# Row sums between the matmuls of the first feed-forward product, one matmul for two bounds, and the first normalisation and the stores on ScalarE

## The edit

The row sums of y squared, until now four fp32 matmuls in a row ahead of O, are issued one by one, each behind one of the four matmuls of one F1 tile. The bound of x joins the matmul that takes y's bounds, which moves from behind the third F1 tile to ahead of it. The first normalisation goes from VectorE (subtract, multiply) to ScalarE (scale and shift; GpSimd computes the shift in two more small operations). The stores are issued by ScalarE in place of SyncE. The orders on ScalarE, VectorE and GpSimd are rotated: the second half of hid_hi comes ahead of the second normalisation, the residual and its statistics are taken at the end of the step before, and one hid_lo pair lies between k and k*v.

```diff
@@ TensorE
+            def sum_rows(tts):
+                for tt in tts:
+                    last = nc.tensor.matmul(ps_s[:, tt:tt + 1], y_sqs[:, tt * P:(tt + 1) * P], ones_col[:, :],
+                                            start=True, stop=True)
+                    if tt == TT - 1:
+                        last.then_inc(s_sums, 1)
@@ O
-                pe.wait_ge(s_ysqs, c + 1)
-                pe.wait_ge(s_yq, c + 1)
-                for tt in range(TT):
-                    last = nc.tensor.matmul(ps_s[:, tt:tt + 1], ...)
-                last.then_inc(s_sums, 1)
+                if k < 2:
+                    pe.wait_ge(s_ysqs, c + 1)
+                    pe.wait_ge(s_yq, c + 1)
+                    sum_rows(range(TT))
@@ F1
+                    if sums_of is not None:
+                        pe.wait_ge(s_ysqs, sums_of + 1)
+                        pe.wait_ge(s_yq, sums_of + 1)
+                        if left > 3:
+                            pe.wait_ge(s_xtmp, sums_of + 3)
                     for dc in range(DC):
                         for n, xx in enumerate((x1_hi, x1_lo)):
                             last = nc.tensor.matmul(f1_bank[hc % NF], ...)
+                            if sums_of is not None:
+                                sum_rows((2 * dc + n,))
@@ sum_bounds
+                n = DC
+                if left > 4:
+                    pe.wait_ge(s_xsq, c + 3)
+                    n = DC + 1
-                nc.tensor.matmul(ps_bounds[:, 0:DC], ones_16[:, :], bounds_16[:, 0:DC], start=True,
+                nc.tensor.matmul(ps_bounds[:, 0:n], ones_16[:, :], bounds_16[:, 0:n], start=True,
@@ TensorE step
-                    F1(i + 1, left - 1, range(2, 3), True)
                     pe.wait_ge(s_ms, i + 2)
                     sum_bounds(i + 2, left)
+                    F1(i + 1, left - 1, range(2, 3), True)
                     mid = HC - 2 if left > 3 else HC // 2 + 1
-                    F1(i + 1, left - 1, range(3, mid), True)
+                    F1(i + 1, left - 1, range(3, mid - 1), True)
+                    F1(i + 1, left - 1, range(mid - 1, mid), True, sums_of=i + 2)
                     O(i + 2, 2, last_chunk=left == 3)
                     F1(i + 1, left - 1, range(mid, HC), True)
-                    if left > 4:
-                        pe.wait_ge(s_ms, i + 3)
-                        sum_xbound(i + 4)
@@ ScalarE
+            def norm1(c, b, j):
+                act.wait_ge(s_ushift, c)
+                act.wait_ge(s_stored[j], 16 * b + 16)
+                for tt in range(TT):
+                    nc.scalar.activation(res[j][:, tt, :], u[:, tt, :], ACT.Identity, bias=u_shift[:, tt:tt + 1],
+                                         scale=u_rstd[:, tt:tt + 1]).then_inc(s_x1, 1)
+            def store(c, j):
+                act.wait_ge(s_zout, TT * c + 2 * TT)
+                act.sem_inc(s_issued, 1)
+                act.dma_start(out_v[c], res[j][:, :, :]).then_inc(s_stored[j], 16)
+            def second_part(i, b, j, left):
+                hh(i, tile_groups(left)[1])
+                r_gates(i + 2, (j + 2) % CPB, (0,))
+                norm1(i + 1, b + (j + 1) // CPB, (j + 1) % CPB)
+                x1h_rows(i + 1, (j + 1) % CPB)
+                r_gates(i + 2, (j + 2) % CPB, (1,))
+                if left > 3:
+                    xh_rows(i + 3, (j + 3) % CPB)
@@ ScalarE step
                 if left > 2:
                     ysq(i + 2, (0,))
+                    if left > 4:
+                        xsq(i + 4, b + 1, j, looped=True)
                     ysq(i + 2, (1,))
                 if left > 3:
                     gelu(i + 1, range(0, 3))
                     yh(i + 2)
                     gelu(i + 1, range(3, HC - 2))
                     hh(i + 1, tile_groups(left - 1)[0])
-                    if left > 4:
-                        xsq(i + 4, b + 1, j)
                     gelu(i + 1, range(HC - 2, HC))
+                    second_part(i + 1, b + (j + 1) // CPB, (j + 1) % CPB, left - 1)
                     norm2(i, j)
...
+                if left > 1:
+                    store(i, j)
@@ VectorE
+            def first_part(i, b, j, left):
+                residual1(i + 1, (j + 1) % CPB, o_tok if left > 2 else o_last)
+                if left > 2:
+                    ustats(i + 1)
+                    kvs(i + 2, (j + 2) % CPB, 0, between=lambda: hl(i, pairs[0]))
...
@@ VectorE step (pairs now cover all eight tiles)
-                if left > 1:
-                    norm1(i + 1, b + (j + 1) // CPB, (j + 1) % CPB)
                 if left > 2:
-                    for part in pairs:
+                    for part in pairs[1:]:
                         hl(i, part)
                     x1l_rows(i + 1, (j + 1) % CPB)
-                    for part in singles:
-                        hl(i, part)
...
+                if left > 2:
+                    first_part(i + 1, b + (j + 1) // CPB, (j + 1) % CPB, left - 1)
```

More of the change, by code:

```diff
@@ L131, in postln_layer_kernel @@
         u_rstd = sb("u_rstd", [P, TT])
+        u_neg = sb("u_neg", [P, TT])
+        u_shift = sb("u_shift", [P, TT])
         res = [sb(f"res{n}", [P, TT, D]) for n in range(CPB)]
@@ L210, in postln_layer_kernel @@
         s_zst, s_zmv, s_zve, s_zrstd, s_zout = sem("zst_s"), sem("zmv_s"), sem("zve_s"), sem("zrstd_s"), sem("zout_s")
+        s_uneg, s_ushift = sem("uneg_s"), sem("ushift_s")
         s_zneg, s_zshift = sem("zneg_s"), sem("zshift_s")
@@ L242, in postln_layer_kernel @@
         ACT_TILES = [h for h in range(HC) if h not in POOL_TILES]
-        pairs = [slice(h, h + 2) for h in range(0, HC - 2, 2)]
-        singles = [slice(h, h + 1) for h in range(HC - 2, HC)]
+        pairs = [slice(h, h + 2) for h in range(0, HC, 2)]
         block = ctx.enter_context(nc.Block())
@@ L291, in step @@
                     transpose(x_t, x_st).then_inc(s_xt, 16)
-                if left > 1:
-                    sp.wait_ge(s_zout, TT * i + 2 * TT)
-                    sp.dma_start(out_v[i], res[j][:, :, :]).then_inc(s_stored[j], 16)
-                else:
+                if left == 1:
                     for half in (slice(0, 2), slice(2, TT)):
@@ L346, in R @@
                         last.then_inc(s_proj, 1)
+            def sum_rows(tts):
[4 more added lines that the diff above has]
+                        last.then_inc(s_sums, 1)
             def O(c, k, last_chunk=False):
                 dst = o_last if last_chunk else o_tok
-                pe.wait_ge(s_ysqs, c + 1)
-                pe.wait_ge(s_yq, c + 1)
-                for tt in range(TT):
-                    last = nc.tensor.matmul(ps_s[:, tt:tt + 1], y_sqs[:, tt * P:(tt + 1) * P], ones_col[:, :],
-                                            start=True, stop=True)
-                last.then_inc(s_sums, 1)
+                if k < 2:
+                    pe.wait_ge(s_ysqs, c + 1)
+                    pe.wait_ge(s_yq, c + 1)
+                    sum_rows(range(TT))
                 pe.wait_ge(s_yh, c + 1)
@@ L388, in T1, with F1 @@
                 transposes(ps_f[:, :, :], res[j], c).then_inc(s_t1, 1)
-            def F1(c, left, tiles=range(HC), moved=False, gates=2):
+            def F1(c, left, tiles=range(HC), moved=False, gates=2, sums_of=None):
                 if moved:
@@ L406, in F1 @@
                                                     stop=(dc == DC - 1 and n == 1))
-                    last.then_inc(s_f1, 1)
+                            if dc == DC - 1 and n == 1:
+                                last.then_inc(s_f1, 1)
+                            if sums_of is not None:
+                                sum_rows((2 * dc + n,))
             def sum_xbound(c):
@@ L634, in gelu, with xsq @@
                                          scale=f1_scale[:, hc:hc + 1]).then_inc(s_gelu, 1)
-            def xsq(c, b, j, first=False):
+            def xsq(c, b, j, first=False, looped=False):
                 act.wait_ge(s_x_in[j], 16 * b + 16)
-                if not first:
+                if looped:
+                    act.wait_ge(s_xbounds, CPB)
+                    act.wait_ge(s_bounds, c - 2)
+                elif not first:
                     act.wait_ge(s_xbounds, c)
@@ L758, in prologue, with step @@
                 act.wait_ge(s_ready, 1)
-                gelu(0)
-                take_alpha2_row()
+                gelu(0, range(0, HC - 2))
                 act.wait_ge(s_ready, 2)
                 hh(0, tile_groups(NCH)[0])
[L764 to L771, removed]
+                gelu(0, range(HC - 2, HC))
+                take_alpha2_row()
+                second_part(0, 0, 0, NCH)
+            def second_part(i, b, j, left):
[4 more added lines that the diff above has]
+                r_gates(i + 2, (j + 2) % CPB, (1,))
                 if left > 3:
                     xh_rows(i + 3, (j + 3) % CPB)
+            def step(i, b, j, left):
+                if left == 2:
+                    x1h(i + 1, 2)
                 if left > 2:
```

(60 more changed lines are left out.)

## The program it belongs to

```
r = sigmoid(x Wr^T);  k = x Wk^T;  v = x Wv^T
scale[t] = exp(t * log(sigmoid(decay)))
state = cumsum(k * v / clip(scale, 1e-10)) * scale
y = rmsnorm(r * state) * ln_w
x1 = layernorm(x + y Wo^T)
h = gelu(x1 bw1^T + b1)              # bw = alpha * sign(w), alpha = mean |w| of a row; H = 1024
out = layernorm(x1 + h bw2^T + b2)
```

## Where the time went without the edit

| what | value |
|---|---|
| median of the timed runs | 877.14 us |
| the profiled execution, time and span | 877.47 us, 875.6 us |
| mean granted clock of TensorE | 0.987 |
| busy: PE, DVE, ACT, POOL | 837.8, 792.4, 607.4, 307.4 us |
| F2 matmuls (L442), 1984 | 443.0 us |
| second normalisation on ScalarE (L648), 128 | 66.5 us, 601 ns each |
| transposing DMAs, issue to landing | 4.2 us |
| first normalisation on VectorE (L884), the four of one chunk from 452.10 us on | 1.37 us |
| hid_lo tiles on VectorE (L912): two single ones from 458.11 us; three pairs from 453.38 us | 1.41 us; 3.67 us |
| transposing DMAs issued from 458.40 us; weight load of F1 that follows | at 463.41 us |

### Its profile

How to read it: one execution, slowest core, us unless ns; L and a number is a source line. 1 busy time by engine, 2 the same in 40 slices (tenths; PEclk the granted TensorE clock), 3 DMA queues, 4 the chain that set the end, 5 groups by cost and what they waited for, 6 DMA issues and landing times.

```text
span 875.6 us, 16754 instructions
## 1 busy us (share of the span) xinstructions
PE 837.8 (96%) x5421; PEld 528.0 (60%) x5421; DVE 792.4 (91%) x1550; ACT 607.4 (69%) x856; POOL 307.4 (35%) x511
## 2 busy tenths in 40 slices
PE   6799999999999999999999999999999999999974
PEld 4456666566656556665656666665666566566653
DVE  3979999999999999999999999999999999999965
ACT  5897667766666776666777666677676667766645
POOL 4432233442333443333344333244423324432223
PEclk9989999999999999999999999999999999999988
DMA  8104545434544433554533355453345444333322
GB/s 232 34 25 73 121 98 112 106 71 98 120 108 107 107 89 74 113 120 96 120 96 92 75 120 120 96 120 93 75 95 120 114 102 111 92 73 84 73 49 73
DMA packets 165671, 85.24 MB, mean 97 GB/s; under 512 B 125968, under 2 KB 161296, under 8 KB 165648
## 3 DMA queue, kind: packets, MB, share of 16 engines
q1 hardware_dynamic: 158928, 67.65, 31.4%
q0 software_dynamic: 4608, 16.78, 9.7%
q10 hardware_dynamic: 2112, 0.53, 0.6%
HBM read 20.45 MB, written 16.78 MB: 43 GB/s over the span
## 4 chain that ended last, share of the span: by engine, by line
PE 50%; DVE 31%; issue 8%; ACT 6%; DMA 2%; POOL 1%; DVEq 1%; ACTq 0%; SPq 0%; POOLq 0%
PE ps_f L404 15%; PE ps_r L343 13%; DVE hid_lo L912 10%; DVE state L842 6%; PE ps_o L365 6%; PE ps_o L442 5%; PE ps_r L404 4%; DVE res L884 3%; DVE x_st L894 3%; PE ps_o L370 3%; DVE kvg L833 3%; PE ps_s L353 3%; DVE k_sb L828 2%; ACT hid L632 2%; DVE y L845 2%
## 5 line engine op out<-in xcount | busy, mean ns | idle before, releaser
L442 PE MATMUL ps_o<-w2T,hid_hi 128*128 128x256 f16 x992 | 221.7, 274 | 2.5 <-DVE hid_lo L912 1.2
L442 PE MATMUL ps_o<-w2T,hid_lo 128*128 128x256 f16 x992 | 221.3, 273 | 0.0
L343 PE MATMUL ps_r<-x_t,proj_hi 128*128 128x512 f16 x768 | 198.0, 380 | 2.4 <-DVE k_sb L828 1.8
L404 PE MATMUL ps_f<-x_t,w1T 128*128 128x512 f16 x768 | 181.7, 379 | 4.4 <-DMA x_t<-x_st 1.0
L1167 POOL TENSOR_TENSOR y_sqs<-y_sq 128x512 f32<-128x512 f32 x32 | 46.8, 1461 | 355.2 <-ACT y_sq L607 355.2
L912 DVE SCALAR_TENSOR_TENSOR hid_lo<-hid,hid_scale,hid_hi 128x1024 f16<-128x1024 f32 (+1 forms) x166 | 163.8, 1034 | 4.6 <-ACT hid_hi L654 4.0
L607 ACT ACTIVATE y_sq<-y 128x512 f32<-128x512 f32 x64 | 40.3, 630 | 181.0 <-DVE y L845 181.0
L632 ACT ACTIVATE hid<-ps_f,b1c,f_scale 128x512 f32<-128x512 f32 x192 | 138.3, 767 | 9.8 <-PE ps_f L404 9.3
L654 ACT ACTIVATE hid_hi<-hid,hid_scale 128x2048 f16<-128x2048 f32 (+1 forms) x72 | 128.3, 1784 | 0.3
L343 PEld LDWEIGHTS ps_r<-x_t,proj_hi 128*128 128x128 f16 x768 | 72.9, 98 | 89.1 <-issue 5.3
L404 PEld LDWEIGHTS ps_f<-x_t,w1T 128*128 128x128 f16 x768 | 72.2, 98 | 83.9 <-ACT hid L632 10.8
(11 more groups left out here) (167 smaller groups left out, 1344.1 us busy)
## 6 DMA issues: line engine op xcount, KB each, us to landing
x_in<-in_L_attn_x_dram SPq DMA_DIRECT2D x32, 512.0 KB, 4.6
res<-b_row POOLq DMA_DIRECT2D x32, 512.0 KB, 6.5
out_dram<-res SPq DMA_DIRECT2D x31, 512.0 KB, 3.2
w_in<-in_L_ffn_w_dram SPq DMA_DIRECT2D x2, 1024.0 KB, 15.6
x_t<-x_st SPq DMA_TRANSPOSE x59, 4.2
b_row<-in_L_ffn_b_dram ACTq DMA_DIRECT2D x1, 512.0 KB, 12.5
out_dram<-res SPq DMA_DIRECT2D x2, 256.0 KB, 2.1
proj_in<-in_L_attn_Wk_dram SPq DMA_DIRECT2D x1, 256.0 KB, 5.1
```

Of the source, the lines that this page charges most:

```text
L343: last = nc.tensor.matmul(ps_r[:, m, :], w[:, m, dc, ec * P:(ec + 1) * P], xx[:, :, dc, :], start=(n == 0), stop=(n == 3 * DC - 1))
L404: last = nc.tensor.matmul(f1_bank[hc % NF], w1T[:, dc, hc * P:(hc + 1) * P], xx[:, :, dc, :], start=(dc == 0 and n == 0), stop=(dc == DC - ...
L442: last = nc.tensor.matmul(o_tok[:, tt, :], hh[:, hc, tt * P:(tt + 1) * P], w2T[:, hc, :], start=(hc == 0 and n == 0), stop=(hc == HC - 1 a ...
```

## Timing with the edit

Run time went down by 2.9%.

The changed kernel takes 851.12 us (median of 4 runs, 850.95 to 852.04) against 877.07 us for the kernel before: a ratio of 0.9706, 95% interval 0.969 to 0.9723. It is 26 us faster, where 10 us were predicted. The profiled execution took 851.19 us, with a span of 849.6 us at a granted clock of 0.99.

A forecast was written before the change was run, and what follows sets the result against it. The prediction took TensorE to bound the loop: 0.49 us of gaps a step, perhaps 0.1 us lost on the sums, net 0.36 to 0.4 us, in 28 steps 10 us: 877.1 - 10 = 867 us, range 861 to 873.5 (8 of 10).

The forecast's parts named there:

- TensorE bounds the loop, so the change is worth what it takes out of TensorE's stream: Loop step of 25.76 us: TensorE, busy 837.8 of 875.6 us, sets the time, as long as no other engine becomes late.
- Three gaps shrink by 0.49 us a step: TensorE's waits at x's bound (0.14 us), y's bounds ahead of F1 (0.15 us) and hid_lo in F2 (0.2 us) go.
- pure cost of the small matmul: Matmul for y's bounds ahead of F1: about 0.15 us of its 0.30 us gap was forecast to stay.
- The row sums gain nothing one by one, perhaps lose 0.1 us; the net is 0.36 to 0.4 us a step: Row sums between F1 matmuls: four times 0.2 to 0.24 us exposed, against 0.81 us in a row; net 10 us in 28 steps.
- VectorE gets slack and ScalarE takes the work in time in which it waited: VectorE ends with slack; ScalarE, busy 607.4 us, takes four more operations of about 0.5 us a step while it waited.
- Strongest way to slower: x1's rows late at the transposing DMA: x1's path through GpSimd and ScalarE's queue: rows 1.4 us late make F1 wait 0.6 us a step, 884 us; slower 0.08.

## Review

### Why the change gave 26 us where 10 were forecast

The main cause of the 26 us: a step of the loop became 0.90 us shorter on TensorE, 0.63 us of it in waits and 0.27 us in the row sums, and it could do so in good part because VectorE was relieved of the first normalisation. In the kernel before TensorE did not set the step alone, though it was busy for 96% of the span. The path that ended last went through VectorE (13.50 us of 25.76), ScalarE and a small matmul. With the first normalisation alone put back on VectorE the changed kernel took 865.07 us, 14 us more, and a step 25.27 us, since TensorE waited again, for the transposing DMA of x1. As changed, TensorE runs without a wait at 24.86 us a step, and only then do the shorter row sums count: putting them back in a row cost 0.26 us a step, 7.6 us in 29 steps, in the changed kernel (859.57 us in all), and placing them one by one in the kernel before gave nothing (ratio 0.9997, 0.9987 to 1.0008).

The forecast was too small by two terms of its sum. It took 0.39 us out of a step (0.49 for the gaps, less 0.1 for the sums) where 0.90 us went. Of the missing 0.51 us the row sums are 0.37 us and the matmul for y's bounds is 0.13 us.

Point by point:

- *TensorE bounds the loop, so the change is worth what it takes out of TensorE's stream.* This step failed for the kernel before: time taken out of the stream alone turned into a longer wait for x_sq (ScalarE's squares of x, which x's bound needs), 8.6 instead of 5.2 us in 500 us. The chain of waits had 31% on VectorE and 50% on TensorE. It holds for the changed kernel, with 89% on TensorE. That it did not spoil the number as well is in part luck: the same change relieved VectorE by so much that everything cut from the stream counted.
- *Three gaps shrink by 0.49 us a step.* This is the smaller of the two terms that were mis-sized. They shrank by 0.63 us: 0.28 ahead of the fourth F1 tile (0.15 forecast), 0.13 at x's bound (0.14), 0.22 at hid_lo in F2 (0.2). Two of the three were right. The first missed because 0.15 us was kept as the pure cost of the small matmul. Between 512-column matmuls it costs 0.02 us: twelve F1 matmuls with it take 2.61 us, and twelve at 0.216 us are 2.59 us.
- *The row sums gain nothing one by one, perhaps lose 0.1 us; the net is 0.36 to 0.4 us a step.* This is the larger of the two, and the step that made most of the miss. Every small pass was priced at a weight load of 0.10 us wherever it stands. In a row, eight passes cost 0.81 us; one sum of two passes behind a 512-column matmul costs 0.14 us, so four cost 0.54 us, and 0.27 us a step is gained. (Redone with the prediction's own terms, four sums of 0.2 to 0.24 us against 0.81 us, the net would have been 0.34 to 0.50 us a step, 10 to 14 us.) The page "TensorE: Matmul & The Clock Gate" of the Trainium skill, in its part on what happens when a matmul is issued, says that weight loads are pulled ahead of matmuls in flight, so that the next weights load while the present matmul runs. The trace agrees for the bounds' matmul, whose weight load stands at 427.06 us, 0.21 us ahead of it and under an F1 matmul, and in part for a sum: of its two loads, from 429.89 to 430.30 us, most lies under the F1 matmul that ends at 430.27 us.
- *VectorE gets slack and ScalarE takes the work in time in which it waited.* Right: VectorE went from 792.4 to 754.1 us busy, ScalarE went from 607.4 to 685.4 us busy, and with its second normalisation moved ahead of the first the time was 851.8 us, no different.
- *Strongest way to slower: x1's rows late at the transposing DMA.* It did not happen with ScalarE normalising, but the mechanism is real: with VectorE normalising in the new order F1 did wait for that DMA, 0.37 us in the step looked at.

Not settled: of the 26 us, moving x_sq earlier on ScalarE gave 3.0 us in the kernel before, and that with the sums one by one 5.7 us, where 8 to 11 us had been expected; the changed kernel with VectorE normalising is about 12.7 us faster than before, so some 7 us seem to belong to the rest of the reordering (pairs of hid_lo, the second half of hid_hi earlier, the merged bound) in a mix that was not separated. The parts do not add up to separate gains, because each path around the step hides the ones that are shorter. The first normalisation was not moved alone in the kernel before, and moving the stores to ScalarE was not tried alone.

### What to carry to other kernels

Before pricing a cut in the busiest engine's stream, look at the first wait behind the cut. Here it was TensorE's 0.28 us for x_sq, once in a step, and it told that another path ended later; the cut in front of it only made that wait longer. Neither the busy share (96%) nor the chain that the profile prints, which ran through the row sums, told this. Then several changes must be judged together, since one that gives nothing alone (the sums) can be worth 7.6 us once another has relieved the path beside it. In this kernel the four small fp32 sums were cheaper one at a time behind long matmuls than in a row.

### What the runs showed of the hardware

A bf16 matmul of 3 columns between two 512-column fp16 matmuls cost 0.02 us, and an fp32 matmul of one column (two passes) 0.14 us; in a row, two passes took 0.20 us. The transposing DMAs took 4.2 us from issue to landing as a median in the kernel before, 4.3 us in the changed one and 4.6 us with the normalisation back on VectorE, where the one on the chain of waits took 4.95 us; what makes them differ was not looked into.
